# GpSimd's writes and reads of the destination map move to steps without a gather, and a fifth dense tile stands between the two edge stretches

## The chip, the cores and the metric

One core of one Trainium2 chip. The metric is device microseconds for one execution, the median of several runs. The profile is one execution of its own.

## The reference, cut to what matters

Two graph layers over 50,000 nodes of 128 features and 12,500 edges, all in float32. `dst` is sorted; `src` is random.

```python
h = relu(layernorm(x))
neigh = segment_sum(h[src], dst)              # 12,500 gathered rows
u = neigh + segment_sum(e, dst)
out = relu(u @ W1 + b1) @ W2 + b2 + h         # W1: 128 x 512
x = x + layernorm(out) * gamma + beta         # layer 0
h = relu(layernorm(x))
m = silu(concat(h[src], e) @ mw1 + mb1)       # messages
agg = segment_sum(m, dst)
x = x + h + silu(concat(h, agg) @ uw1 + ub1) @ uw2 + ub2    # layer 1
```

A node that is nobody's destination has u = 0 and agg = 0. Its row needs neither edge sum: that is a dense row.

## The kernel before

Rows are handled in tiles of 896 (7 groups of 128). Three kinds of tile go through one pipeline:

- SRC (14 tiles): the rows x[src] of 896 edges, gathered by GpSimd. They give the edge sums of layer 0 and, as h1 rows, the message inputs of layer 1.
- DST (14 tiles): the rows x[dst] of 896 edges, gathered by GpSimd, with the edge sums of layer 0 added through the hidden layer (`hidden` and `aggregate`, four chunks each).
- DENSE (56 tiles): all 50,000 rows in order, loaded whole by SyncE's queue, computed as though no edge ended there, and stored to `out`. The rows that are destinations are written over at the end.

`plan` (L52) writes the order of the 84 tiles by hand: `first` is 14 SRC with 9 DENSE among them (positions 0 to 22), `gap` is 4 DENSE (23 to 26), `second` is DST and DENSE in turn (27 to 54), and `rest` is 29 DENSE (55 to 83). Each engine runs one `step(t)` for every step s, in order. Tile q is gathered or loaded in step q-3, its first statistics are taken by VectorE in step q, ScalarE makes h from them (L952, "h(q)") in step q. Later steps finish it: VectorE adds y in step q+7 (L1341), SyncE stores it in step q+8 (L793). A position of `plan` and the number of a step thus go together. No engine skips ahead: what is issued in step s stands in its queue in front of all of step s+1.

GpSimd (step at L857) has four jobs:

- Gathers (L871). For a SRC or DST tile at s+3 it waits for h(s-1), since the buffer of x has a ring of four, and issues seven indirect DMAs.
- Map writes (L886). Layer 1 needs for each edge the row in which its source node's h1 stands, if that source is also a destination. A table in DRAM holds that row by node. It is written in 14 sets of seven indirect DMAs, before it is first read. `SLOTS` (L99 to L103) says in which steps: in every step whose own tile is DENSE, one set, behind the gather of that step where it has one, and two in the last. That is steps 2, 5, 7, 10, 12, 15, 17, 20, 22, 23, 24 and 25, and sets 12 and 13 in step 26. Of these, 5, 10, 15, 24 and 26 hold a gather too.
- Map reads (L902). 14 sets of seven, one in each step whose tile is DST: 27, 29, ..., 53. A copy to `slot_of_src` follows one step later (L929).
- Later: the replacement of message rows (L922) and the scatter of layer 1's rows for destinations to `out` (L545).

ScalarE in a step: h (L952), the second normalisation (L983), h1 of the tile four back (L1037), each seven instructions; for a DENSE tile five back the copy `h1T` (L972) and `silu` (L1020); for DST tiles the four chunks of the hidden layer (L964), chunks 0 and 1 in the step two ahead of the tile, 2 and 3 in the step one ahead. Chunk 3 stands behind `silu`.

The end of the kernel: from step MSG0 = 57 the 14 message tiles, from step UPD0 = 73 the 14 update tiles run beside the last DENSE tiles. For update tile n SyncE loads its inputs (L446, L454, L459) in `update_sync`, TensorE and ScalarE work it, VectorE adds it (L476, "UY n") in step UPD0+n+3, SyncE stores it in the step after (L465), GpSimd loads it (L531) and scatters it in the next steps (L545). In SyncE's queue the load of x for tile s+3 (L743) waits for h(s-1) and stands ahead of the store of y (L793) and of `update_sync`. The last load of x is in step 80 (tile 83).

Of the kernel before, what the change touches and what calls it, by code (L numbers as in the profile page):

```python
# [37 lines left out]
G = 7  # L38
GR = G * P
# [5 lines left out]
NEWTON = (3 / 8) ** 0.2  # L45
PAIRS = (G + 1) // 2
BETWEEN = 9

SRC, DST, DENSE = "src", "dst", "dense"


def plan(n_edge_groups, n_dense_groups):  # L52

    between = BETWEEN
    first = []
    for n in range(n_edge_groups):
        first.append(SRC)
        first += [DENSE] * ((n + 1) * between // n_edge_groups - n * between // n_edge_groups)
    gap = [DENSE] * 4
    second = [DST, DENSE] * n_edge_groups  # L60
    rest = [DENSE] * (n_dense_groups - between - n_edge_groups - 4)
    kinds = first + gap + second + rest
    msg = len(first + gap + second) + 2
    return kinds, [], len(first), msg, msg + n_edge_groups + 2
# [18 lines left out]
def gnn_program(nc, x, e, src_t, dst_t, prev_t, keys, after, ident, edge_no, edge_row, w1, b1, w2, b2, gamma, beta,  # L83
# [4 lines left out]
    NG = NT // G  # L88
# [7 lines left out]
    MEET = src_span + 1  # L96
    MEET1 = MSG0 + NG + 3
    TICKS = max(UPD0 + NG + 7, NQ + 9)
    SLOTS = {}  # L99
    for q in range(NQ):  # L100
        if kinds[q] == DENSE and len(SLOTS) < NG - 1:
            SLOTS[q] = [len(SLOTS)]
    SLOTS[max(SLOTS)].append(NG - 1)  # L103
    assert max(SLOTS) < min(q for q in range(NQ) if kinds[q] == DST)
    LAST_DST = max(q for q in range(NQ) if kinds[q] == DST)

    def is_kind(q, *which):
# [62 lines left out]
    with ctx:  # L170
# [183 lines left out]
        htd_t = sem("h1_dst_transposed")  # L354
        htd_done = sem("h1T_dst_done")
        htd_stored = sems("h1T_dst_stored", 2)
        zd_stored = sems("x1_dst_stored", 2)
        hid_mm = sem("hid_mm")
        hid_act = sem("hid_act")
        agg_mm = sem("agg_mm")  # L360
# [72 lines left out]
        def update_sync(sp, t):  # L433
            i, n, there = update(t)
            if there:
                if n == 0:
                    for k in range(2):
                        sp.wait_ge(htd_stored[k], 16 * (NG // 2))
                        sp.wait_ge(zd_stored[k], 16 * (NG // 2))
                if n >= 4:  # L440
                    sp.wait_ge(uy_mm, i - 3)
                else:
                    k = NG - 4 + n
                    sp.wait_ge(msum_done, k + 1)
                    sp.wait_ge(msg_stored[k % 4], 16 * (k // 4 + 1))
                sp.dma_start(UHT[n % 4], ht_d[i]).then_inc(uh_in[n % 4], 16)  # L446
            i, n, there = update(t, 2)
            if there:
                if n >= 4:
                    sp.wait_ge(um_done, i - 3)  # L450
                else:
                    sp.wait_ge(msum_done, NG - 3 + n)
                sp.wait_ge(msum_stored[n % 4], ring4(n))
                sp.dma_start(UA[n % 4], sum_d[1, i]).then_inc(ua_in[n % 4], 16)  # L454
                if n >= 4:
                    sp.wait_ge(uy_done, i - 3)
                else:
                    sp.wait_ge(mt_done, NG)
                sp.dma_start(UZ[n % 4][:], group_rows(zd_d, i * GR)).then_inc(uz_in[n % 4], 16)  # L459
# [266 lines left out]
        def _(sp):  # L726
# [9 lines left out]
            def step(t):  # L736
# [43 lines left out]
                    sp.dma_start(group_rows(to, t.at(lambda q: number(q) * GR, 5)), H1[(s - 5) % 2][:]).then_inc(h1_stored[(s - 5) % 2], 16)  # L780
                if is_kind(s - 5, DST):
                    n = number(s - 5)
                    sp.dma_start(group_rows(zd_d, t.at(lambda q: number(q) * GR, 5)), Z[(s - 5) % 4][:]).then_inc(zd_stored[n % 2], 16)
                if is_kind(s - 7, DST):
                    n = number(s - 7)
                    sp.wait_ge(htd_done, t.at(lambda q: number(q) + 1, 7))
# [58 lines left out]
        def _(pool):  # L845
# [10 lines left out]

            def step(t):  # L857
                s = t.s
                if is_kind(s + 3, SRC, DST):
                    n = count(s + 3, SRC, DST) - 1  # L860
                    index = SRCI if kinds[s + 3] == SRC else DGI
                    if n >= 2:
                        pool.wait_ge(x_gathered[n % 2], t.at(lambda q: 16 * G * ((count(q, SRC, DST) - 1) // 2), -3))
                    pool.tensor_copy(IX[n % 2][:], index[:, bass.ds(t.at(lambda q: number(q) * G, -3), G)]).then_inc(index_done, 1)
                    if s >= 1:
                        pool.wait_ge(h_done, t.at(lambda q: q + 1, 1))
                        pool.wait_ge(x_beta, t.at(lambda q: q + 1, 1))
                    pool.wait_ge(index_done, t.at(lambda q: count(q, SRC, DST), -3))
                    take_waits(pool)
                    for u in range(G):  # L870
                        pool.indirect_dma_start(  # L871
                            out=X[(s + 3) % 4][:, u, :], out_offset=None, in_=x,
                            in_offset=bass.IndirectOffsetOnAxis(ap=IX[n % 2][:, u:u + 1], axis=0),
                            bounds_check=last_node, oob_is_err=False).then_inc(x_gathered[n % 2], 16)
                for n in SLOTS.get(s, ()):
                    if n == 0:
                        pool.wait_ge(ready, 1)
                        pool.wait_ge(slots_cleared, 16)
                    if n >= 2:
                        pool.wait_ge(slots_set[n % 2], 16 * G * (n // 2))  # L880
                    pool.tensor_copy(MX[n % 2][:], LIX[:, n * G:(n + 1) * G]).then_inc(map_index_done, 1)
                    pool.tensor_copy(MV[n % 2][:], ROW[:, n * G:(n + 1) * G]).then_inc(map_index_done, 1)
                    pool.wait_ge(map_index_done, 2 * (n + 1))
                    take_waits(pool)
                    for u in range(G):
                        pool.indirect_dma_start(  # L886
                            out=slot_d, out_offset=bass.IndirectOffsetOnAxis(ap=MX[n % 2][:, u:u + 1], axis=0),
                            in_=MV[n % 2][:, u:u + 1], in_offset=None,
                            bounds_check=last_node, oob_is_err=False).then_inc(slots_set[n % 2], 16)
                if is_kind(s, DST):  # L890

                    n = number(s)
                    if n == 0:
                        for k in range(2):
                            pool.wait_ge(slots_set[k], 16 * G * (NG // 2))
                    pool.tensor_copy(MX[n % 2][:], SRCI[:, bass.ds(t.at(lambda q: number(q) * G), G)]).then_inc(map_index_done, 1)
                    if n >= 2:
                        pool.wait_ge(slot_kept, t.at(lambda q: number(q) - 1))
                    pool.wait_ge(map_index_done, t.at(lambda q: 2 * NG + count(q, DST)))
                    take_waits(pool)  # L900
                    for u in range(G):
                        pool.indirect_dma_start(  # L902
# [4 lines left out]
                if there:  # L907
# [12 lines left out]
                    for u in range(G):  # L920
# [2 lines left out]
                            out=MH[n % 4][:, u, :], out_offset=None, in_=hd_d,  # L923
                            in_offset=bass.IndirectOffsetOnAxis(ap=IX[n % 2][:, u:u + 1], axis=0),
                            bounds_check=last_edge, oob_is_err=False).then_inc(over[n % 4], 16)
                if is_kind(s - 1, DST):
                    n = number(s - 1)
                    pool.wait_ge(slots_got[n % 2], t.at(lambda q: ring(q, 16 * G), 1))
                    pool.tensor_copy(SLOT[:, bass.ds(t.at(lambda q: number(q) * G, 1), G)], MV[n % 2][:]).then_inc(slot_kept, 1)  # L929
                update_pool(pool, t, last_node)  # L930

            run(pool, step, -3, TICKS, loops)
# [6 lines left out]
        def _(act):  # L939
            act.wait_ge(ready, 1)  # L940

            def step(t):
# [61 lines left out]
                if there:  # L1004
# [4 lines left out]
                        act.wait_ge(mm_done, i - 1)  # L1009
                    act.copy(HD[:, n % 2, :], PS[1][:, 0:GR]).then_inc(mh_done, 1)  # L1010

                if is_kind(s + 2, DST):
                    hidden(0, -2)

                if is_kind(s - 5, DENSE):
# [2 lines left out]
                    if n >= 2:  # L1018
                        act.wait_ge(y_mm, t.at(lambda q: number(q) - 1, 5))
                    act.activation(flat(S1[n % 2]), PS[0][:, 0:GR], ACT.Silu, bias=UB[:, 0:1], scale=1.0).then_inc(silu_done, 1)  # L1020
                if is_kind(s + 1, DST):
                    hidden(3, -1)
                if is_kind(s + 2, DST):
                    hidden(1, -2)

# [31 lines left out]
        def _(pe):  # L1057
# [17 lines left out]
            def step(t):  # L1075
# [18 lines left out]
                def aggregate(c, back):  # L1094

                    if c == 0:
                        if number(s - back) >= 1:
                            pe.wait_ge(g_done, t.at(lambda q: q - 1, back))
                        bias(pe, PS[3], 0)
                    pe.wait_ge(hid_act, t.at(lambda q: number(q) * HC + c + 1, back))  # L1100
                    for u in range(G):
# [56 lines left out]
                if is_kind(s - 5, DST):  # L1158
                    pe.wait_ge(h1_done, t.at(lambda q: q + 1, 5))
                    pe.wait_ge(silu_done, t.at(lambda q: count(q, DENSE), 5))  # L1160
                    for u in range(G):
                        ins = pe.transpose(PS[0][:, u * P:(u + 1) * P], H1[(s - 5) % 2][:, u, :], ID[:])
                    ins.then_inc(htd_t, 1)
# [57 lines left out]
        def _(dve):  # L1221
# [39 lines left out]
            def step(t):  # L1261
# [41 lines left out]
                for j in range(PAIRS):  # L1303
# [4 lines left out]
                    if j == 3 and exists(s - 4):  # L1308
                        dve.wait_ge(mul_done, t.at(lambda q: q + 1, 4))
                        dve.wait_ge(x_beta, t.at(lambda q: q + 1, 4))  # L1310
                        if s >= 8:
                            dve.wait_ge(h1_done, t.at(lambda q: q + 1, 8))
                            if is_kind(s - 8, DST):
                                dve.wait_ge(zd_stored[number(s - 8) % 2], t.at(ring, 8))
                            if is_kind(s - 8, DENSE):
                                dve.wait_ge(y_done, t.at(lambda q: number(q) + 1, 8))
                        dve.tensor_tensor(Z[s % 4][:], W[s % 4][:], XB[s % 4][:], ALU.add).then_inc(z_done, 1)
# [81 lines left out]
```

## Time and profile before

| what | us |
|---|---|
| median of 3 runs | 1213.82 (1211.94 to 1219.68) |
| the profiled execution | 1211.17 |
| its span, first to last instruction | 1208.6 |
| what lies around the span | 2.6 |

The profile shows the profiled execution. A step of a view is not marked as such: the row L1242 is the first instruction of a step on VectorE, a row of L952 is h of the step's tile.

### The profile page before, as it was taken

Reading aid. Unit: us, or ns where it says so; the run is one execution under the profiler, and the core shown is the slowest. Engines: PE = TensorE matmul, PEld = TensorE weight load, DVE = VectorE, ACT = ScalarE, POOL = GpSimd, SP = SyncE. Lnnn points to the kernel's source line nnn. Section 1 sums busy time; section 2 is a strip of 40 time slices with the busy share of each in tenths; the row PEclk is TensorE's granted clock in tenths of the full one; section 3 lists DMA queues with packets and bytes.
Section 4 is the critical chain, followed back from the end, with each engine's and each line's share of the span. In section 5 each row is a group of like instructions: output and inputs, shape, how many; then the busy total and the mean of one; then the engine's idle time right before and its main releaser. Section 6 shows DMA issues by size and latency. Waiting matters only on the chain. (4 is left out here: it accounts for less than half of the span.)

```text
span 1208.6 us, 14254 instructions
## 1 busy us (share of the span) xinstructions
PE 792.5 (66%) x3728; PEld 510.7 (42%) x3728; DVE 937.0 (78%) x2369; ACT 896.4 (74%) x2004; POOL 748.1 (62%) x808
## 2 busy tenths in 40 slices
PE   2221444544278597878887874488888767799990
PEld 1110232322145264655565552255555334556650
DVE  3689889888997467888788879989999877677510
ACT  0376878878898487889889888699999766677540
POOL 5758586787287777677776700588886000477764
PEclk9985666666689798999999986699999989999996
DMA  5457564646332133333443334757876546676741
GB/s 151 158 165 186 143 222 153 204 162 176 130 111 58 42 112 120 126 114 116 166 141 112 103 149 144 261 172 264 293 251 234 155 181 203 224 281 234 238 168 58
DMA packets 77615, 201.84 MB, mean 167 GB/s; under 512 B 20430, under 2 KB 23367, under 8 KB 77533
## 3 DMA queue, kind: packets, MB, share of 16 engines
q1 hardware_dynamic: 57596, 174.99, 42.1%
q0 software_dynamic: 19936, 25.93, 8.2%
q8 instruction: 30, 0.49, 0.2%
q14 instruction: 53, 0.43, 0.1%
HBM read 110.54 MB, written 96.64 MB: 171 GB/s over the span
## 5 line engine op out<-in xcount | busy, mean ns | idle before, releaser
L952 ACT ACTIVATE work<-x_in,minus_mean_rstd,rstd 128x128 f32<-128x128 f32 x588 | 235.0, 482 | 121.1 <-DVE minus_mean_rstd L1258 121.0
L871 POOL DMA_INDIRECT x_in<-in_x,gather_index x196 | 218.7, 1116 | 60.0 <-issue 60.0
L1037 ACT ACTIVATE h<-x,minus_mean_rstd,rstd 128x128 f32<-128x128 f32 x588 | 234.8, 486 | 0.0
L983 ACT ACTIVATE work<-work,minus_mean_rstd,rstd 128x128 f32<-128x128 f32 x588 | 234.7, 483 | 0.0
L1185 PE MATMUL ps<-h1T,UW 128*128 128x512 f32 x224 | 122.7, 679 | 122.6 <-ACT h1T L972 122.4
L293 DVE BATCH_NORM_STATS2 stats<-x_in 128x6 f32<-128x256 f32 x336 | 141.1, 424 | 28.7 <-DMA x_in<-in_x,gather_index 28.7
L1341 DVE TENSOR_TENSOR y<-ps,x 128x896 f32<-128x896 f32 x56 | 60.6, 1082 | 114.6 <-PE ps L1142 101.0
L886 POOL DMA_INDIRECT slot_of_node_scratch<-map_value,map_index x98 | 123.1, 1256 | 27.8 <-issue 27.8
L922 POOL DMA_INDIRECT msg_h<-h_dst_scratch,gather_index x98 | 121.2, 1236 | 27.9 <-issue 27.9
L902 POOL DMA_INDIRECT map_value<-slot_of_node_scratch,map_index x98 | 111.6, 1139 | 33.1 <-issue 33.1
L293 DVE BATCH_NORM_STATS2 stats<-work 128x6 f32<-128x256 f32 x336 | 125.9, 415 | 0.0
L1091 PE MATMUL ps<-uT,W 128*128 128x512 f32 x224 | 102.1, 581 | 31.7 <-ACT hidden L964 31.7
L293 DVE BATCH_NORM_STATS2 stats<-x 128x6 f32<-128x256 f32 x336 | 119.2, 417 | 2.9
L1185 PEld LDWEIGHTS ps<-h1T,UW 128*128 128x128 f32 x224 | 45.9, 227 | 178.1 <-ACT h1T L972 142.4
L1111 PE MATMUL ps<-ident,work 128*128 128x128 f32 x98 | 24.6, 429 | 131.8 <-ACT hidden L995 131.8
L1142 PEld LDWEIGHTS ps<-UW,silu 128*128 128x128 f32 x784 | 97.7, 194 | 15.9 <-issue 1.8
L1138 PE MATMUL ps<-h,ident 128*128 128x512 f32 x224 | 103.9, 588 | 0.0
L1142 PE MATMUL ps<-UW,silu 128*128 128x128 f32 x784 | 97.4, 277 | 0.0
L1298 DVE TENSOR_TENSOR work<-work,gamma_row 128x896 f32<-128x896 f32 x84 | 91.0, 1083 | 4.8 <-ACT work L983 4.7
L1102 PE MATMUL ps<-W,hidden 128*128 128x128 f32 x784 | 93.5, 277 | 0.0
L972 ACT COPY h1T<-ps 128x896 f32<-128x896 f32 x56 | 49.8, 890 | 57.4 <-PE ps L1155 35.9
L1102 PEld LDWEIGHTS ps<-W,hidden 128*128 128x128 f32 x784 | 89.7, 192 | 5.2 <-issue 5.2
(131 smaller groups left out, 1476.5 us busy)
## 6 DMA issues: line engine op xcount, KB each, us to landing
x_in<-in_x SPq DMA_DIRECT2D x56, 448.0 KB, 4.6
out<-y SPq DMA_DIRECT2D x56, 448.0 KB
same_key_row<-same_key_scratch SPq DMA_DIRECT2D x22, 448.0 KB, 6.2
sumT_scratch<-sumT SPq DMA_DIRECT2D x22, 448.0 KB, 5.1
uT<-sumT_scratch SPq DMA_DIRECT2D x22, 448.0 KB, 5.4
e_in<-in_e SPq DMA_DIRECT2D x14, 448.0 KB, 5.3
eT_scratch<-hidden SPq DMA_DIRECT2D x14, 448.0 KB, 3.2
vT_scratch<-vT SPq DMA_DIRECT2D x14, 448.0 KB, 3.7
```

The lines of the kernel that those rows point to most:

```text
L293: return dve.bn_stats(st[:, which, 2 * j:2 * j + 2, :].rearrange("p t k -> p (t k)"), paired(rows, j))
L871: pool.indirect_dma_start(out=X[(s + 3) % 4][:, u, :], out_offset=None, in_=x, in_offset=bass.IndirectOffsetOnAxis(ap=IX[n % 2][:, u:u + 1 ...
L886: pool.indirect_dma_start(out=slot_d, out_offset=bass.IndirectOffsetOnAxis(ap=MX[n % 2][:, u:u + 1], axis=0), in_=MV[n % 2][:, u:u + 1], i ...
L902: pool.indirect_dma_start(out=MV[n % 2][:, u:u + 1], out_offset=None, in_=slot_d, in_offset=bass.IndirectOffsetOnAxis(ap=MX[n % 2][:, u:u ...
L922: pool.indirect_dma_start(out=MH[n % 4][:, u, :], out_offset=None, in_=hd_d, in_offset=bass.IndirectOffsetOnAxis(ap=IX[n % 2][:, u:u + 1], ...
L952: ins = act.activation(W[s % 4][:, u, :], X[s % 4][:, u, :], ACT.Relu, bias=nb[:, 0, u:u + 1], scale=rs[:, 0, u:u + 1])
L983: ins = act.activation(W[(s - 2) % 4][:, u, :], W[(s - 2) % 4][:, u, :], ACT.Identity, bias=nb[:, 1, u:u + 1], scale=rs[:, 1, u:u + 1])
L1037: ins = act.activation(H1[q % 2][:, u, :], Z[q % 4][:, u, :], ACT.Relu, bias=nb[:, 2, u:u + 1], scale=rs[:, 2, u:u + 1])
L1102: ins = pe.matmul(PS[3][:, u * P:(u + 1) * P], HD[:, c, u * P:(u + 1) * P], W2[:, c, :], start=False, stop=(c == HC - 1), skip_group_check ...
L1138: pe.matmul(PS[2][:, lo:hi], ID[:], flat(H1[(s - 6) % 2])[:, lo:hi], start=False, stop=False, skip_group_check=True)
L1142: ins = pe.matmul(PS[2][:, u * P:(u + 1) * P], S1[n % 2][:, u, :], U2[:], start=False, stop=True, skip_group_check=True)
L1185: ins = pe.matmul(PS[0][:, lo:hi], UW[:, 0, :], flat(HT[number(s - 5) % 2])[:, lo:hi], start=True, stop=True)
```

## The change

- `plan`: `gap` has 5 DENSE instead of 4, `rest` 28 instead of 29. `BEYOND` = 14 leaves the pattern of `second` as it was. The first DST is at 28, `second` ends at 55. MSG0 becomes 58, UPD0 74; the number of tiles stays 84, so the last load of x stays in step 80.
- Map writes: only in steps that issue no gather (the tile at s+3 is DENSE), and written ahead of the gathers in the step. Sets 0 to 13 fall in steps 2, 4, 7, 9, 12, 14, 17, 19, 20, 21, 22, 23, 24, 26. The first gather of a DST tile is in step 25, the second in step 27.
- Map reads (`GETS`): in steps without a gather from 28 on: 28, 30, ..., 52 and 53. Relative to the first DST this is as before (it was a step without a gather then too), but for the last set, which comes one step earlier.
- The stores of x1 for DST tiles count on four semaphores instead of two, with the same wait for the same store.
- ScalarE: chunk 3 of `hidden` stands ahead of `silu` instead of behind it. A step has both only where the next tile is DST and the tile five back is DENSE: now steps 27, 29, 31 (the DST tiles stand at even positions now).
- TensorE: the waits of `aggregate` and of the transposes of DST tiles are written for a general pattern; for this pattern they ask for what was already asked.

```diff
+BEYOND = 14
+GAP = 5
...
-    gap = [DENSE] * 4
-    second = [DST, DENSE] * n_edge_groups
-    rest = [DENSE] * (n_dense_groups - between - n_edge_groups - 4)
+    gap = [DENSE] * GAP
+    second = []
+    for n in range(n_edge_groups):
+        second.append(DST)
+        second += [DENSE] * ((n + 1) * BEYOND // n_edge_groups - n * BEYOND // n_edge_groups)
+    rest = [DENSE] * (n_dense_groups - between - BEYOND - GAP)
...
-    SLOTS = {}
-    for q in range(NQ):
-        if kinds[q] == DENSE and len(SLOTS) < NG - 1:
-            SLOTS[q] = [len(SLOTS)]
-    SLOTS[max(SLOTS)].append(NG - 1)
-    assert max(SLOTS) < min(q for q in range(NQ) if kinds[q] == DST)
+    FIRST_DST = kinds.index(DST)
+    free = [q for q in range(FIRST_DST - 1) if kinds[q + 3] == DENSE]
+    SLOTS = {q: [] for q in free}
+    for n in range(NG):
+        SLOTS[free[max(n - (NG - len(free)), 0)]].append(n)
+    free = [q for q in range(FIRST_DST - 1, MSG0) if kinds[q + 3] == DENSE and q not in SLOTS]
+    GETS = dict(zip(free, range(NG)))
+    assert len(GETS) == NG
...
-        zd_stored = sems("x1_dst_stored", 2)
+        zd_stored = sems("x1_dst_stored", 4)
...
+                for n in SLOTS.get(s, ()):
...
                 if is_kind(s + 3, SRC, DST):
                     n = count(s + 3, SRC, DST) - 1
...
-                for n in SLOTS.get(s, ()):
...
-                if is_kind(s, DST):
-
-                    n = number(s)
+                if s in GETS:
+                    n = GETS[s]
...
-                if is_kind(s - 1, DST):
-                    n = number(s - 1)
-                    pool.wait_ge(slots_got[n % 2], t.at(lambda q: ring(q, 16 * G), 1))
-                    pool.tensor_copy(SLOT[:, bass.ds(t.at(lambda q: number(q) * G, 1), G)], MV[n % 2][:]).then_inc(slot_kept, 1)
+                if s - 1 in GETS:
+                    n = GETS[s - 1]
+                    pool.wait_ge(slots_got[n % 2], 16 * G * (n // 2 + 1))
+                    pool.tensor_copy(SLOT[:, n * G:(n + 1) * G], MV[n % 2][:]).then_inc(slot_kept, 1)
...
+                if is_kind(s + 1, DST):
+                    hidden(3, -1)
                 if is_kind(s + 2, DST):
                     hidden(0, -2)
...
                     act.activation(flat(S1[n % 2]), PS[0][:, 0:GR], ACT.Silu, bias=UB[:, 0:1], scale=1.0).then_inc(silu_done, 1)
-                if is_kind(s + 1, DST):
-                    hidden(3, -1)
...
-                            pe.wait_ge(g_done, t.at(lambda q: q - 1, back))
+                            pe.wait_ge(g_done, 1 + max(q for q in range(s - back) if kinds[q] == DST))
...
                     pe.wait_ge(silu_done, t.at(lambda q: count(q, DENSE), 5))
+                    if number(s - 5) >= 1:
+                        pe.wait_ge(htd_done, number(s - 5))
```

## Rows read from the trace of the kernel before

**Rows 1.** The page, busy time by engine.
```profile
PE 792.5 (66%) x3728; PEld 510.7 (42%) x3728; DVE 937.0 (78%) x2369; ACT 896.4 (74%) x2004; POOL 748.1 (62%) x808
```

**Rows 2.** A window: bounds, length; PE, PEld, DVE, ACT, POOL; clock, DMA, GB/s.
```profile
378.00:454.00 76.00, 58.34 (x304) 38.45 (x304) 42.57 (x111) 52.18 (x113) 58.34 (x70) 0.91 0.28 83
```

**Rows 3.** Waits in the stretch 378 to 454 us: total, times, longest.
```profile
DVE stats L293 <- DMA x_in<-in_x,gather_index: 17.0, 1, 17.0
ACT work L952 <- DVE minus_mean_rstd L1258: 13.5, 1, 13.5
DVE y L1341 <- DMA out<-y: 6.9, 1, 6.9
```

**Rows 4.** GpSimd's timeline, 321 to 410 us: start, length, instruction, idle before.
```profile
321.72 0.18 POOL L416 TENSOR_TENSOR sink<-ones 1x1 f32<-1x1 f32 x1 [22.67 <-ACT work L952]
322.06 1.07 POOL L871 DMA_INDIRECT x_in<-in_x,gather_index  x1 [0.15 <-issue]
...
400.51 1.05 POOL L871 DMA_INDIRECT x_in<-in_x,gather_index  x1 [0.49 <-issue]
...
409.35 0.20 POOL L929 COPY slot_of_src<-map_value 128x7 int32<-128x7 int32 x1
```

**Rows 5.** ScalarE's timeline: the starts of h(25) to h(32).
```profile
337.48 2.80 ACT L952 ACTIVATE work<-x_in,minus_mean_rstd,rstd 128x128 f32<-128x128 f32 x7 [1.33 <-DVE minus_mean_rstd L1258]
...
350.21 2.79 ACT L952 ACTIVATE work<-x_in,minus_mean_rstd,rstd 128x128 f32<-128x128 f32 x7
...
360.25 2.80 ACT L952 ACTIVATE work<-x_in,minus_mean_rstd,rstd 128x128 f32<-128x128 f32 x7
...
387.59 2.79 ACT L952 ACTIVATE work<-x_in,minus_mean_rstd,rstd 128x128 f32<-128x128 f32 x7
...
416.26 2.80 ACT L952 ACTIVATE work<-x_in,minus_mean_rstd,rstd 128x128 f32<-128x128 f32 x7 [13.52 <-DVE minus_mean_rstd L1258]
...
445.10 2.79 ACT L952 ACTIVATE work<-x_in,minus_mean_rstd,rstd 128x128 f32<-128x128 f32 x7
```

**Rows 6.** VectorE's timeline: the starts of steps 26 and 27.
```profile
331.47 0.19 DVE L1242 TENSOR_SCALAR chain<-stats 128x21 f32<-128x21 f32 x1
...
340.98 0.19 DVE L1242 TENSOR_SCALAR chain<-stats 128x21 f32<-128x21 f32 x1
```

**Rows 7.** The page's groups: count, busy, mean ns, idle before.
```profile
L293 DVE BATCH_NORM_STATS2 stats<-x_in 128x6 f32<-128x256 f32 x336 | 141.1, 424 | 28.7 <-DMA x_in<-in_x,gather_index 28.7
...
L1020 ACT ACTIVATE silu<-ps,UB 128x896 f32<-128x896 f32 x56 | 56.2, 1004 | 30.1 <-PE ps L1185 30.0
...
L972 ACT COPY h1T<-ps 128x896 f32<-128x896 f32 x56 | 49.8, 890 | 57.4 <-PE ps L1155 35.9
```

**Rows 8.** Two-input add or multiply on VectorE in 710 to 765, then in 322 to 378 us.
```profile
L1298 DVE TENSOR_TENSOR work<-work,gamma_row x5: 1086/1087/1089, 714.3 to 758.8; 128x896 f32<-128x896 f32 x5
...
L1298 DVE TENSOR_TENSOR work<-work,gamma_row x5: 1078/1080/1081, 326.3 to 372.4; 128x896 f32<-128x896 f32 x5
```

**Rows 9.** VectorE's timeline: UY 0, 4, 5, 6 and 13.
```profile
985.49 1.09 DVE L476 TENSOR_TENSOR e_in<-ps,msg_h 128x896 f32<-128x896 f32 x1 [1.87 <-PE ps L515]
...
1050.00 1.09 DVE L476 TENSOR_TENSOR e_in<-ps,msg_h 128x896 f32<-128x896 f32 x1 [1.87 <-PE ps L515]
...
1067.13 1.09 DVE L476 TENSOR_TENSOR e_in<-ps,msg_h 128x896 f32<-128x896 f32 x1 [1.86 <-PE ps L515]
...
1080.37 1.09 DVE L476 TENSOR_TENSOR e_in<-ps,msg_h 128x896 f32<-128x896 f32 x1 [1.85 <-PE ps L515]
...
1173.19 1.09 DVE L476 TENSOR_TENSOR e_in<-ps,msg_h 128x896 f32<-128x896 f32 x1 [1.87 <-PE ps L515]
```

**Rows 10.** SyncE's queue: the last load of x.
```profile
1047.02 0.33 SPq L743 DMA_DIRECT2D x_in<-in_x  x1
```

**Rows 11.** Waits in SyncE's queue, 420 to 450 us.
```profile
SPq L780 <- ACT h L1037: 21.5, 1, 21.5
```

**Rows 12.** GpSimd's timeline: the load of the last update tile.
```profile
1177.34 0.57 POOL L531 DMA_DIRECT2D e_in<-y_dst_scratch  x1 [2.40 <-DMA y_dst_scratch<-e_in]
```

More of the change, by code:

```diff
@@ L438, in update_sync @@
                         sp.wait_ge(htd_stored[k], 16 * (NG // 2))
-                        sp.wait_ge(zd_stored[k], 16 * (NG // 2))
+                    for k in range(4):
+                        sp.wait_ge(zd_stored[k], 16 * ((NG - k + 3) // 4))
                 if n >= 4:
@@ L782, in step @@
                     n = number(s - 5)
-                    sp.dma_start(group_rows(zd_d, t.at(lambda q: number(q) * GR, 5)), Z[(s - 5) % 4][:]).then_inc(zd_stored[n % 2], 16)
+                    sp.dma_start(group_rows(zd_d, t.at(lambda q: number(q) * GR, 5)), Z[(s - 5) % 4][:]).then_inc(zd_stored[n % 4], 16)
                 if is_kind(s - 7, DST):
@@ L858, in step @@
                 s = t.s
+                for n in SLOTS.get(s, ()):
+                    if n == 0:
+                        pool.wait_ge(ready, 1)
+                        pool.wait_ge(slots_cleared, 16)
+                    if n >= 2:
+                        pool.wait_ge(slots_set[n % 2], 16 * G * (n // 2))
+                    pool.tensor_copy(MX[n % 2][:], LIX[:, n * G:(n + 1) * G]).then_inc(map_index_done, 1)
+                    pool.tensor_copy(MV[n % 2][:], ROW[:, n * G:(n + 1) * G]).then_inc(map_index_done, 1)
+                    pool.wait_ge(map_index_done, 2 * (n + 1))
+                    take_waits(pool)
+                    for u in range(G):
+                        pool.indirect_dma_start(
+                            out=slot_d, out_offset=bass.IndirectOffsetOnAxis(ap=MX[n % 2][:, u:u + 1], axis=0),
+                            in_=MV[n % 2][:, u:u + 1], in_offset=None,
+                            bounds_check=last_node, oob_is_err=False).then_inc(slots_set[n % 2], 16)
                 if is_kind(s + 3, SRC, DST):
@@ L874, in step @@
                             bounds_check=last_node, oob_is_err=False).then_inc(x_gathered[n % 2], 16)
-                for n in SLOTS.get(s, ()):
[L876 to L889, printed above, removed]
-                if is_kind(s, DST):
-                    n = number(s)
+                if s in GETS:
+                    n = GETS[s]
                     if n == 0:
@@ L895, in step @@
                             pool.wait_ge(slots_set[k], 16 * G * (NG // 2))
-                    pool.tensor_copy(MX[n % 2][:], SRCI[:, bass.ds(t.at(lambda q: number(q) * G), G)]).then_inc(map_index_done, 1)
+                    pool.tensor_copy(MX[n % 2][:], SRCI[:, n * G:(n + 1) * G]).then_inc(map_index_done, 1)
                     if n >= 2:
-                        pool.wait_ge(slot_kept, t.at(lambda q: number(q) - 1))
-                    pool.wait_ge(map_index_done, t.at(lambda q: 2 * NG + count(q, DST)))
+                        pool.wait_ge(slot_kept, n - 1)
+                    pool.wait_ge(map_index_done, 2 * NG + n + 1)
                     take_waits(pool)
@@ L1313, in step @@
                             if is_kind(s - 8, DST):
-                                dve.wait_ge(zd_stored[number(s - 8) % 2], t.at(ring, 8))
+                                dve.wait_ge(zd_stored[number(s - 8) % 4], ring4(number(s - 8)))
                             if is_kind(s - 8, DENSE):
```

## The prediction

> **What bounds the kernel now.** I read the page first [rows 1]. VectorE is busy for 78% of the span, ScalarE for 74%: both lead, neither fills it. The page's chain of waits says nothing here (it ends in GpSimd's last scatters), so I cut the span into windows and looked for one in which all engines are less busy than in its neighbours. That is 378 to 454 us: VectorE 42.6 of 76 us, ScalarE 52.2 [rows 2]. The waits of that window [rows 3] name the reason: VectorE stood 17.0 us for a gathered x, ScalarE then 13.5 us for VectorE, and VectorE 6.9 us for a store of y. GpSimd's timeline shows why the gather was late [rows 4]. GpSimd idled 22.7 us in step 24 until h(23) was there, and then did eight sets without a rest, from 322.06 to 409.35 us: the gathers of DST tiles 27, 29 and 31, map writes 10 to 13 and map read 0. That is 87.3 / 8 = 10.9 us a set. The third gather (tile 31) began at 400.51, though h(27), its condition, was done at 360.25 + 2.8 = 363.05 [rows 4, 5]: 37 us late. Nowhere else is a gather late to a like degree: in the whole run VectorE waited 28.7 us for gathers [rows 7], so 17.0 of it is this one and 11.7 the two others together.
>
> **Part 1, the map writes.** Nothing is added or removed: 14 sets before and after. Three of the four sets that stood behind the first DST gather (10 to 12) now come ahead of it, where the idle 22.7 us and the added gap step (10.5, part 2) leave 33.2 us for 3 x 10.9 = 32.7. Only set 13 is left between the first and the second DST gather. From step 19 to step 27 GpSimd then has one set a step, 10.9 us against steps of 9.5 to 14 us, so it drifts by some us at most, where it was 37 us behind. The gather of the third DST (step 29) becomes free when h(28) is done, and its rows are wanted two to three steps later, over 20 us, for a set of 10.9 us. The stall goes. Its worth is not VectorE's 17.0 us: in this stretch ScalarE paces the steps, and it stood 13.5 us [rows 3]. I take **-13.5**; ends: 0 if something else holds h(30) by as much, and -17.0 - 4.8 = -21.8 if VectorE's whole stall counts and most of the 6.9 us for the store of y (without what TensorE would have cost it there, which I put at 2.1) goes too. I keep the store's wait. It comes from order: in step 32 SyncE stood 21.5 us for h1 of the first DST tile before it could store y of a gap tile [rows 11], and the new order has that same pair one step later.
>
> What else moves: in steps 4, 9 and 14 a map write now comes ahead of the gather of a later step, instead of in steps 5, 10 and 15. Gathers there start up to 10 us earlier or 4 us later, and VectorE did not wait for them. Nothing.
>
> A row against the move: with GpSimd idle (710 to 765 us) a two-input multiply of VectorE takes 1087 ns, and with GpSimd busy (322 to 378 us) 1080 ns [rows 8]. So more GpSimd work beside dense VectorE work costs VectorE nothing. The Trainium skill (GPSIMD Engine Reference, Specifications) says that GpSimd shares its SBUF interfaces with VectorE and contends with its instructions of two SBUF inputs; by that rule the moved sets would slow adds like these. This trace doesn't show it for indirect DMAs.
>
> **Part 2, the fifth gap tile.** One more step stands before the DST stretch, and one fewer beside the end. I compare ScalarE's steps [rows 5]. Before, step 25 (hidden chunks 0 and 1 and a dense tile's copy and silu) took 350.21 - 337.48 = 12.7, step 26 10.0. Steps 27 to 31 took 445.10 - 360.25 = 84.85, without the stall of 13.52 71.3: 14.3 a step. These five are dear because in each both the hidden layer and a dense tile five back are in work, and ScalarE and TensorE take turns. Now there are six of them (27 to 32, dense tiles 22 to 27), and ahead of them step 25 without the hidden chunks, at VectorE's pace (9.5 [rows 6] and 1.0 for a y: 10.5), and step 26 with chunks 0 and 1 but without copy and silu (12.7 - 0.9 - 1.0 = 10.8 [rows 7]). So 10.5 + 10.8 + 6 x 14.3 = 107.1 against 12.7 + 10.0 + 71.3 = 94.0: **+13.1**. Ends: +9.5 (a bare step on VectorE) and +16 (above 14.3 by what the dearest of the five, 402.74 to 387.59 = 15.2, stands over the mean, and as much again). That is 402.74 = 416.26 - 13.52.
>
> **Part 3, chunk 3 ahead of silu.** In three steps ScalarE does a chunk of 1.0 us while TensorE makes silu's input, instead of idling. At most 3 x 0.9 = 2.7; nothing where TensorE is the later of the two in the next step. I take **-1.3**; ends -2.7 and +1 (silu a little later for TensorE).
>
> **Part 4, the end.** UY 0 to UY 5 came at 985.49 to 1067.13, 16.3 us apart, the last of these gaps 17.1; UY 6 to UY 13 at 13.3 us [rows 9]. The change of pace falls on the last load of x at 1047.02 [rows 10]: as long as SyncE's queue has one, it waits for h(s-1) in front of the loads of the update tile. That load stays in step 80, and the update tiles come one step later, so one gap fewer has the slow pace: 17.1 - 13.2 = **-3.9**; ends -6 (two gaps near it) and 0. What follows UY 13 is as before, 1208.6 - 1173.2 = 35.4 us. GpSimd can follow: it waited 2.40 us for the last update tile's store [rows 12], and its earlier sets move ahead by the same gains.
>
> **No cost.** The map reads stand as before relative to the DST tiles, and the last one, a step earlier, is used in the message stage only. Four semaphores for the x1 stores and the rewritten TensorE waits ask for the same events. One more tick is a step in which only the last scatter runs, as the last one did before.
>
> **Sum.** -13.5 + 13.1 - 1.3 - 3.9 = -5.6. On the profiled execution: span 1208.6 - 5.6 = 1203.0, with the 2.6 around it 1205.6. That execution lies 2.65 below the median, so on the median 1213.8 - 5.6 = 1208.2.
>
> **Rivals.**
>
> *B, the stall is worth all of VectorE's wait and the added step is cheap.* Then -21.8 + 9.5 - 1.3 - 3.9 = -17.5: 1196.3. For it: VectorE leads on the page, and a delay of its chain may return in TensorE and SyncE later (the 6.9). Against: ScalarE's own wait was 13.5, and its steps before and after the stall were full.
>
> *C, slower: the transition is paced by ScalarE and TensorE in turn, and the stall hides in it.* Without the stall SyncE's h1 and y stores come no earlier relative to ScalarE, VectorE reaches y sooner and waits for the store for 6.9 more; the sixth dear step costs 16, and the end gives nothing: -13.5 + 6.9 + 16 = +9.4: 1223.2. It decides if the steps 27 to 32 take over 16 us each. For it: the wait of 21.5 us in SyncE's queue. Against: TensorE and ScalarE were both idle in the stall.
>
> *D, the change doesn't do what it says:* the third gather is late again, since GpSimd's sets of up to 11.5 us meet steps of 9.5. Then 13.1 - 1.3 - 3.9 = +7.9: 1221.7. Against: 22.7 us of idle stood ready.
>
> **How the numbers follow.** Forecast 0.55, B 0.23, C 0.12, D 0.10. A measurement tells about 1% from no change, here 12.1 us. B is beyond that by most of its width (0.20), the forecast by a little of its own range, -14 to +3 (0.05): faster 0.25. C and D lie at 8 to 9 and pass 12 with a third of their chance: slower 0.07. Same 0.68. The range goes from B (with 2 below it) to the point between D and C: 1194 to 1222.
>
> **What would show it.** Right: no wait of VectorE for a gather over 5 us after 300 us; GpSimd never behind h by more than a set at the third DST; ScalarE's six steps at 14 us; the first steady DST pair some 5 to 8 us earlier; four slow UY gaps instead of five. Wrong: such a gather wait (D); y waiting for stores over 10 us, or steps of 16 (C); the steady pairs over 12 us earlier than before (B).

## The result, and the profile after

The changed kernel takes 1208.35 us (median of 7 runs, 1206.38 to 1215.69) against 1213.82 before: a ratio of 0.9945, interval 0.992 to 0.9969. That is 6.7 us less on 1213.8, between 3.8 and 9.7, so the interval lies below no change, but the gain is under the 1% that the prediction took as the least that a measurement tells. The profiled execution took 1208.35, with a span of 1205.7, 2.9 below the span of before. Single executions of one kernel differ by up to 10 us (1206.38 to 1215.69 here), more than these two spans do. So what a change is worth goes by the ratios below, and the traces are used to find where the time is.

The page, busy time by engine, and the group of VectorE's first statistics (rows 1 and 7 of before answer to them):

```profile
PE 802.0 (67%) x3728; PEld 515.1 (43%) x3728; DVE 937.0 (78%) x2369; ACT 896.6 (74%) x2004; POOL 750.1 (62%) x808
...
L300 DVE BATCH_NORM_STATS2 stats<-x_in 128x6 f32<-128x256 f32 x336 | 141.0, 423 | 7.4 <-DMA x_in<-in_x,gather_index 7.4
```

All waits of VectorE for a gather are 7.4 us now, 28.7 before [rows 7]; none lies behind 300 us. The work is the same to 2 us on every engine but TensorE, which is busy for 9.5 us more at a lower mean clock (0.843 against 0.858).

GpSimd's timeline, at the instruction that stands ahead of each gather of a DST tile (first to fourth), with the idle time before it (compare rows 4):

```profile
330.11 0.18 POOL L423 TENSOR_TENSOR sink<-ones 1x1 f32<-1x1 f32 x1 [0.89 <-ACT work L959]
...
352.05 0.18 POOL L423 TENSOR_TENSOR sink<-ones 1x1 f32<-1x1 f32 x1 [0.18 <-POOL gather_index L887]
...
376.31 0.18 POOL L423 TENSOR_TENSOR sink<-ones 1x1 f32<-1x1 f32 x1 [1.94 <-ACT work L959]
...
405.12 0.18 POOL L423 TENSOR_TENSOR sink<-ones 1x1 f32<-1x1 f32 x1 [9.37 <-ACT work L959]
```

The third gather, 37 us late before [rows 4, 5], now waits 1.94 us for h, and the fourth 9.37: GpSimd is ahead again. The second is late by 2 us (h(26) was done at 347.31 + 2.79 = 350.10) and nobody waits for it.

ScalarE's timeline, the starts of h(25), h(26), h(28), h(29) and h(33), and VectorE's y of tile 22 (compare rows 5; h(33) now has the place that h(32) had, three tiles behind the second DST tile):

```profile
336.69 2.80 ACT L959 ACTIVATE work<-x_in,minus_mean_rstd,rstd 128x128 f32<-128x128 f32 x7 [1.27 <-DVE minus_mean_rstd L1267]
...
347.31 2.79 ACT L959 ACTIVATE work<-x_in,minus_mean_rstd,rstd 128x128 f32<-128x128 f32 x7
...
373.43 2.79 ACT L959 ACTIVATE work<-x_in,minus_mean_rstd,rstd 128x128 f32<-128x128 f32 x7
...
389.63 2.78 ACT L959 ACTIVATE work<-x_in,minus_mean_rstd,rstd 128x128 f32<-128x128 f32 x7
...
446.75 2.79 ACT L959 ACTIVATE work<-x_in,minus_mean_rstd,rstd 128x128 f32<-128x128 f32 x7
```

```profile
379.19 1.09 DVE L1350 TENSOR_TENSOR y<-ps,x 128x896 f32<-128x896 f32 x1 [8.52 <-PE ps L1149]
```

The stall of 13.5 us is gone, and yet h(33) starts at 446.75, where h(32) had started at 445.10: the junction (the steps in which the gap tiles give way to the DST stretch) is 1.65 us later as a whole than before. A new wait stands in it. VectorE waits 8.52 us for TensorE's y of tile 22, and step 28 of ScalarE takes 389.63 - 373.43 = 16.2 us.

The end: VectorE's UY 0, 3, 4, 5 and 13, and SyncE's last load of x (compare rows 9 and 10):

```profile
985.06 1.09 DVE L484 TENSOR_TENSOR e_in<-ps,msg_h 128x896 f32<-128x896 f32 x1 [1.86 <-PE ps L523]
...
1033.44 1.09 DVE L484 TENSOR_TENSOR e_in<-ps,msg_h 128x896 f32<-128x896 f32 x1 [1.86 <-PE ps L523]
...
1050.90 1.09 DVE L484 TENSOR_TENSOR e_in<-ps,msg_h 128x896 f32<-128x896 f32 x1 [1.87 <-PE ps L523]
...
1064.14 1.09 DVE L484 TENSOR_TENSOR e_in<-ps,msg_h 128x896 f32<-128x896 f32 x1 [1.72 <-PE ps L523]
...
1170.20 1.09 DVE L484 TENSOR_TENSOR e_in<-ps,msg_h 128x896 f32<-128x896 f32 x1 [1.86 <-PE ps L523]
```

```profile
1030.46 0.33 SPq L751 DMA_DIRECT2D x_in<-in_x  x1
```

From UY 3 to UY 4, the last slow gap, it is 17.5 us, and 13.2 from UY 4 to UY 5. There are four slow gaps, five before. From UY 0 to UY 13 it is 185.1 us, 187.7 before.

### The profile page after: what moved, and what is told of

Its sections match the earlier page's. It is cut to its first block and busy times, and to the rows that moved or that the text cites. A ratio compares the mean times of both kernels' runs of the same rounds, so it can differ in the third digit from the quotient of the medians.

```text
span 1205.7 us, 14255 instructions
## 1 busy us (share of the span) xinstructions
PE 802.0 (67%) x3728; PEld 515.1 (43%) x3728; DVE 937.0 (78%) x2369; ACT 896.6 (74%) x2004; POOL 750.1 (62%) x808
## 5 line engine op out<-in xcount | busy, mean ns | idle before, releaser
L894 POOL DMA_INDIRECT x_in<-in_x,gather_index x196 | 232.3, 1185 | 56.5 <-issue 56.5
L1194 PE MATMUL ps<-h1T,UW 128*128 128x512 f32 x224 | 126.5, 698 | 114.6 <-ACT h1T L979 114.6
L929 POOL DMA_INDIRECT msg_h<-h_dst_scratch,gather_index x98 | 130.1, 1327 | 27.9 <-issue 27.6
L878 POOL DMA_INDIRECT slot_of_node_scratch<-map_value,map_index x98 | 115.7, 1180 | 27.8 <-issue 27.8
L1149 PEld LDWEIGHTS ps<-UW,silu 128*128 128x128 f32 x784 | 100.8, 199 | 16.9 <-issue 3.6
L1145 PE MATMUL ps<-h,ident 128*128 128x512 f32 x224 | 107.8, 607 | 0.0
L1149 PE MATMUL ps<-UW,silu 128*128 128x128 f32 x784 | 100.2, 281 | 0.0
```

Of the source, the lines that this page charges most:

```text
L878: pool.indirect_dma_start(out=slot_d, out_offset=bass.IndirectOffsetOnAxis(ap=MX[n % 2][:, u:u + 1], axis=0), in_=MV[n % 2][:, u:u + 1], i ...
L894: pool.indirect_dma_start(out=X[(s + 3) % 4][:, u, :], out_offset=None, in_=x, in_offset=bass.IndirectOffsetOnAxis(ap=IX[n % 2][:, u:u + 1 ...
L929: pool.indirect_dma_start(out=MH[n % 4][:, u, :], out_offset=None, in_=hd_d, in_offset=bass.IndirectOffsetOnAxis(ap=IX[n % 2][:, u:u + 1], ...
L1145: pe.matmul(PS[2][:, lo:hi], ID[:], flat(H1[(s - 6) % 2])[:, lo:hi], start=False, stop=False, skip_group_check=True)
L1149: ins = pe.matmul(PS[2][:, u * P:(u + 1) * P], S1[n % 2][:, u, :], U2[:], start=False, stop=True, skip_group_check=True)
L1194: ins = pe.matmul(PS[0][:, lo:hi], UW[:, 0, :], flat(HT[number(s - 5) % 2])[:, lo:hi], start=True, stop=True)
```

## The experiments

All ratios are to the kernel before, run again beside each group of experiments (medians 1213.58 to 1215.85); us worked out from a ratio are on 1213.8. Lines of code are given by the changed kernel. "Steady pairs" are the steps behind the junction, where VectorE's steps are mostly 14.8 and 9.5 us in turn.

**1. The moved map writes without the fifth tile.**

```diff
-GAP = 5
+GAP = 4
```

> The changed kernel with a gap of 4: the map writes moved, no fifth tile. Theory (the late gather was worth ScalarE's 13.5 us, and the fifth tile costs about 15 at the junction and gives 4 back at the end): no gather wait over 5 us after 300 us, about 13 us under before, ratio 0.989, and some 7 us under the changed kernel. Rival 1 (the stall was worth VectorE's 17.0 us and the 6.9 for the store): ratio 0.982. Rival 2 (without the fifth tile the first DST gather is late or the first DST tiles wait for something else, and the stall is replaced): ratio 0.995 to 1.00, as the changed kernel or worse.

Measured: 1196.6 us, ratio 0.9857 (0.983 to 0.9883), 17.4 us less than before and 0.9945 - 0.9857 = 0.0088, 10.7 us, less than the changed kernel. ScalarE's starts of h(25), h(26) and h(32):

```profile
336.76 2.80 ACT L959 ACTIVATE work<-x_in,minus_mean_rstd,rstd 128x128 f32<-128x128 f32 x7 [1.29 <-DVE minus_mean_rstd L1267]
...
349.49 2.79 ACT L959 ACTIVATE work<-x_in,minus_mean_rstd,rstd 128x128 f32<-128x128 f32 x7
...
429.85 2.79 ACT L959 ACTIVATE work<-x_in,minus_mean_rstd,rstd 128x128 f32<-128x128 f32 x7
```

h(32) comes at 429.85 instead of 445.10 [rows 5], 15.3 us earlier: the stall of 13.5 and 1.7 more (0.7 that it had at h(25) already, the rest in the steps around the stall). In the steady pairs VectorE's steps start 14.9 to 16.7 us earlier, and the profiled span is 14.5 us shorter (1194.1). My value of 0.989 lies just above the interval and rival 1's 0.982 just below: the worth lies between them. Rival 2 is out. The store wait of y, 6.9 us before, stays at 5.6 us:

```profile
DVE y L1350 <- DMA out<-y: 5.6, 1, 5.6
```

So the gain comes without the fifth tile, and the fifth tile takes most of it back. This kernel also has the other edits of the change (chunk 3 ahead of `silu`, the semaphores, the last map read). They were not taken out here; experiment 3 finds nothing for chunk 3 in the kernel with five gap tiles.

**2. The fifth tile without the moved writes.**

```diff
-    gap = [DENSE] * 4
+    gap = [DENSE] * 5
...
-    rest = [DENSE] * (n_dense_groups - between - n_edge_groups - 4)
+    rest = [DENSE] * (n_dense_groups - between - n_edge_groups - 5)
```

> The kernel before with a gap of 5, map writes in its old steps. GpSimd then has 4 sets less between the second gather and the third than it had, and a step more of time. Theory: by counting 10.9 us a set from 330 us the second DST gather ends at 385, some 5 us late for step 30, and the third is in time; so the fifth tile alone takes away most of the stall, and the time is that of the changed kernel within 4 us: ratio to before 0.995 to 0.999. Rival (only the moved writes take the stall away): the stall of about 13 stays and the tile adds its own 11, ratio 1.007 to 1.01, with a gather wait over 10 us in the trace.

Measured: 1212.82 us, ratio 0.998 (0.9957 to 1.0003). VectorE's waits for gathers behind 322 us:

```profile
DVE stats L293 <- DMA x_in<-in_x,gather_index: 7.8, 1, 7.8
```

It is 7.8 us once, instead of 17.0 [rows 3]. The fifth tile alone takes away most of the stall, as the count of sets said, since it gives GpSimd one more step; it then costs about as much as it saves. With the fifth tile in place, the moved writes are worth 0.998 - 0.9945 = 0.0035, some 4 us, and the two intervals overlap. Without it they are worth 17.

**3. Chunk 3 behind silu again.**

```diff
-                if is_kind(s + 1, DST):
-                    hidden(3, -1)
                 if is_kind(s + 2, DST):
                     hidden(0, -2)
...
+                if is_kind(s + 1, DST):
+                    hidden(3, -1)
                 if is_kind(s + 2, DST):
                     hidden(1, -2)
```

> The changed kernel with chunk 3 of the hidden layer behind silu again, three steps concerned. Theory of the prediction: 1.3 us slower than the changed kernel, at most 2.7. Rival (TensorE's order sets those steps, ScalarE's order is nothing): no difference, the starts of h(27) to h(33) alike within 1 us.

Measured: 1205.81 us, ratio 0.9937 (0.9915 to 0.9958), not told apart from 0.9945. VectorE's step 29 takes 19.3 us in both kernels, and the six steps from there to the steady pairs are alike to 0.2 us. The order of the two on ScalarE is worth nothing that can be seen; the rival holds.

**4. The load of x behind the loads of the update tile.** In steps from UPD0 on, SyncE's wait for h(s-1) and its load of x stand behind `update_sync`.

```diff
-                if is_kind(s + 3, DENSE):
-                    if s >= 1:
...
+                if is_kind(s + 3, DENSE) and s < UPD0:
+                    load_x()
...
                 update_sync(sp, t)
+                if is_kind(s + 3, DENSE) and s >= UPD0:
+                    load_x()
                 update_store(sp, t)
```

> The changed kernel with SyncE's load of x behind the loads of the update tile in steps from UPD0 on. Theory (the slow gaps of the update tiles, 15 to 18 us, come from the wait for h that stands ahead of the update loads in SyncE's queue): the four or five slow gaps become 13 to 14 us, UY 13 comes some 10 to 14 us earlier, ratio to before 0.985. Rival (the slow gaps come from the traffic or the work of the tiles that still enter): the gaps stay at 15 to 18 us and the time is the changed kernel's within 3 us.

Measured: 1190.11 us, ratio 0.9802 (0.9775 to 0.9828), 17 us under the changed kernel. UY 0, 1, 4, 5 and 13:

```profile
978.12 1.09 DVE L484 TENSOR_TENSOR e_in<-ps,msg_h 128x896 f32<-128x896 f32 x1 [1.87 <-PE ps L523]
...
991.35 1.09 DVE L484 TENSOR_TENSOR e_in<-ps,msg_h 128x896 f32<-128x896 f32 x1 [1.87 <-PE ps L523]
...
1031.05 1.09 DVE L484 TENSOR_TENSOR e_in<-ps,msg_h 128x896 f32<-128x896 f32 x1 [1.83 <-PE ps L523]
...
1044.29 1.09 DVE L484 TENSOR_TENSOR e_in<-ps,msg_h 128x896 f32<-128x896 f32 x1 [1.85 <-PE ps L523]
...
1150.34 1.09 DVE L484 TENSOR_TENSOR e_in<-ps,msg_h 128x896 f32<-128x896 f32 x1 [1.86 <-PE ps L523]
```

Every gap is 13.2 or 13.3 us, though the same loads run and the same tiles enter; from UY 0 to UY 13 that is 12.9 us less than in the changed kernel, and UY 0 itself comes 6.9 us earlier. Two windows (bounds, length, PE, PEld, DVE, ACT, POOL busy, TensorE clock, DMA, GB/s) hold the four slow gaps of the changed kernel and the same four gaps here:

```profile
985.06:1050.90 65.84, 53.30 (x250) 32.38 (x249) 45.40 (x112) 43.52 (x96) 15.15 (x20) 0.95 0.64 226
```

```profile
978.12:1031.05 52.93, 48.95 (x250) 31.55 (x249) 45.10 (x112) 43.10 (x96) 17.48 (x19) 1.00 0.66 234
```

The engines do the same number of instructions on TensorE, VectorE and ScalarE, and the transfers run at 234 GB/s beside gaps of 13.2 us and at 226 beside the slow ones. This shows the mechanism of part 4 and rules traffic out: what made the gaps slow was a wait that stood in SyncE's queue ahead of the update tile's loads.

**5. Experiments 1 and 4 together** (`GAP = 4`, load of x last from UPD0).

> Gap of 4, map writes moved, and the load of x behind the update loads: the two gains seen so far together. If they are separate (junction and end), ratio 0.986 times 0.986 = 0.972, about 1180 us, and under each of the kernels that has one of them. If the end's pace is set by something that the gap tile feeds, under 0.978 is not reached.

Measured: 1178.29 us, ratio 0.9709 (0.9667 to 0.975). The two gains add: 0.9857 times 0.9802 / 0.9945 is 0.9715. Against experiment 4 the fifth tile costs 0.9802 - 0.9709 = 0.0093, 11 us, where there is no slow gap that it could shorten. With slow gaps it costs 10.7 (experiment 1). By part 4 these two should differ by 3.9; the intervals are too wide to tell.

**6. A gap of six** (`GAP = 6`).

> The changed kernel with a gap of 6. Theory (each gap tile costs one more dear step of 14 to 16 at the junction and turns one slow update gap of 17 into 13): some 10 to 12 us over the changed kernel, ratio to before 1.003 to 1.005. Rival (the fifth tile was dear because it put y of tile 22 behind the aggregate of the first DST tile, and a sixth, which puts it back, costs little): at most 5 us over the changed kernel, step 29 or 30 of VectorE under 15 us.

Measured: 1218.39 us, ratio 1.003 (1.0005 to 1.0055), 10.3 us over the changed kernel: the sixth costs what the fifth costs, in all. But the place differs. The steady pairs come 10 us later than in the changed kernel, while the fifth tile had moved them by 15 to 17 us against experiment 1, and VectorE's step 29 is 13.2 us here. So the rival is right that the sixth makes this step short again, and wrong in the price: at most 5 us was told. Behind the junction 3.7 us more are lost where the message stage begins (a step of 15.6 us, 11.9 in the changed kernel). There is one slow update gap fewer, but one of the three left takes 19.7 us, so UY 12 comes 13.9 us later than in the changed kernel. The end gives 2.8 of it back: the two spans differ by 11.1 us.

**7. y ahead of the first aggregate on TensorE.**

```diff
-                if is_kind(s, DST):
-                    aggregate(2, 0)
-
                 if is_kind(s + 1, DST):
                     hidden(2, -1)
...
                     ins.then_inc(y_mm, 1)
+
+                if is_kind(s, DST):
+                    aggregate(2, 0)
```

> The changed kernel with TensorE's aggregate chunk 2 behind the product for y in the step of a DST tile (three steps of the junction have both). Theory (the 19.3 us of step 29 come from y of tile 22 standing behind 42 products of the first aggregate): step 29 falls to 15 to 17 us, the kernel gains 2 to 3 us. Rival (the step is long because TensorE has that much to do at a low clock, in whatever order): the wait moves to the hidden chunks, no difference over 1 us.

Measured: 1209.87 us, ratio 0.9964 (0.9938 to 0.9989), no gain. VectorE's y of tile 22 waits less, but the step is 18.7 us:

```profile
380.01 1.09 DVE L1350 TENSOR_TENSOR y<-ps,x 128x896 f32<-128x896 f32 x1 [6.44 <-PE ps L1146]
```

My theory falls: this order is not what makes step 29 long.

**8. As experiment 5, with the load of x last from MSG0 on.**

> As e5_gap4_x_last, with the load of x last from the message stage on. Theory: in the message stage the steps are 12.3 us, VectorE's own work, and SyncE's order is hidden there; only the first steps of the update stage (16 and 19 us) may gain: 0 to 5 us under e5_gap4_x_last. Rival (message loads are late too): the 12.3 us steps stay but the step in which the message stage begins shortens by 3 or more.

Measured: 1176.77 us, ratio 0.9689 (0.9649 to 0.973), the lowest of all, 3.1% under before and 2.6% under the changed kernel. One step at the start of the update stage falls from 14.8 (experiment 5) to 11.9 us, the steps of 12.3 in the message stage stay. The difference to experiment 5 in time is inside both intervals.

**9. TensorE kept busy ahead of the junction.** The added products go to a PSUM tile that nobody reads at that time.

```diff
+                if s == 25:
+                    pe.wait_ge(sum_done, NG)
+                    pe.wait_ge(vt_out, NG)
+                    busy(60)
...
+                if s == 27:
+                    busy(8)
```

and 5, 16 and 12 more ahead of the other waits of steps 26 and 27.

> The changed kernel with 101 products that nobody reads (ident by ident, 128 columns), put where TensorE idled in steps 25 to 27. Theory (with five gap tiles TensorE has too little to do in steps 26 and 27, its granted clock is 0.50 between 364 and 370 us, where the first hidden chunk 3 and u of tile 22 run, and this makes step 29 the dearest): the clock is 1.00 from about 330 on, step 29 of VectorE falls from 19.3 to 15 or 16 us, the first steady pair comes 3 to 5 us earlier, ratio to before 0.991. Rival (the price of the fifth tile is work, whatever the clock): step 29 stays over 18, the time within 1 us of the changed kernel's or above.

Measured: 1207.36 us, ratio 0.9949 (0.9926 to 0.9973). The window 364 to 370 us, first of the changed kernel, then of this one with its y of tile 22, then of experiment 4 with its y (experiment 4 has the changed kernel's junction, without these products):

```profile
364.00:370.00 6.00, 5.42 (x8) 1.63 (x7) 5.69 (x14) 3.46 (x8) 4.93 (x5) 0.50 0.64 218
```

```profile
364.00:370.00 6.00, 5.31 (x24) 2.82 (x24) 4.71 (x11) 5.04 (x11) 4.85 (x7) 1.00 0.65 223
...
377.41 1.09 DVE L1366 TENSOR_TENSOR y<-ps,x 128x896 f32<-128x896 f32 x1 [6.67 <-PE ps L1161]
```

```profile
364.00:370.00 6.00, 4.07 (x11) 1.58 (x12) 4.60 (x11) 5.04 (x11) 5.15 (x5) 1.00 0.78 243
...
378.62 1.09 DVE L1355 TENSOR_TENSOR y<-ps,x 128x896 f32<-128x896 f32 x1 [6.67 <-PE ps L1154]
```

The clock is at 2.4 GHz where it was at 1.2, and y comes 1.8 us earlier (377.41 against 379.19), h(33) too (444.99 against 446.75). Step 29 is 18.4 us. So the low clock is 1.8 us of the fifth tile's price and no more, and the rival has the rest: step 29 stays over 18 us with the clock at its upper level.

Experiment 4 says the same without any added product. There the clock was at 0.50 earlier, from 356 to 362 us, and back at 1.00 in this window; step 29 is 18.9 us, y waits 6.67 us as here, and ScalarE's six steps from h(27) to h(33) take 85.7 us, as here, against 87.5 in the changed kernel. So the 0.50 in this window belongs to the execution that was profiled and not to every execution of this code: with five gap tiles the clock falls somewhere in these steps, and the place differs. The Trainium skill (TensorE: Matmul & The Clock Gate, Part 1) says that the clock follows how busy the engine has been. The traces agree as far as they go: from 352 to 370 us the clock is 1.00 throughout behind the filled steps, while in the changed kernel and in experiment 4 it falls to 0.50 in them. Why step 29 takes over 18 us at the upper level too stays open. It is 13.8 us with four gap tiles and 13.2 with six.

## Why the prediction came out, and where it did not

The sum was -5.6, the measurement -6.7 (3.8 to 9.7). The sign and the range held, and its two largest terms were too small by up to 4 us each, in opposite directions.

**Part 1, the writes.** The mechanism holds: GpSimd was behind by its own sets, the idle before the first DST gather took three of them, and the third gather now waits for h. The size was low: -13.5 told, -15.3 at h(32), -14.5 in the span and -17.4 (14.2 to 20.6) in the time of experiment 1. ScalarE's wait of 13.5 lies below all of these, since the steps around the stall lost time too. VectorE's wait of 17.0 lies at the upper side; the runs don't settle the value between the two. That the y store's wait stays was right (5.6).

**Part 2, the fifth tile.** This is the term that was furthest off. +13.1 was told for the junction. Measured, with h(33) at 446.75 against h(32) at 429.85 in experiment 1, it is +16.9. Of the 3.8 missed, 1.1 is step 26 (359.2 - 347.3 = 11.9, told 10.8), 1.7 the six dear steps (87.5 us, told 85.8), which is what the low clock cost in this execution (experiments 4 and 9 have 85.7), and 1.0 that the five steps of before are shorter without the stall than I took them to be. I had taken TensorE's part in these steps as given and had not asked for its clock.

**Part 3, chunk 3.** -1.3 was told, and no gain is seen (experiment 3).

**Part 4, the end.** -3.9 was told; the gap from UY 4 to UY 5 went from 17.1 to 13.2, and experiment 4 shows why. The other four slow gaps took together 1.3 us more in this execution (1050.90 - 985.06 = 65.8, and 81.6 - 17.1 = 64.5 before), so UY 0 to UY 13 gained 2.6.

**The sum.** The junction was told as -13.5 + 13.1 - 1.3 = -1.7 and came out at +1.65. UY 0 came 0.4 us earlier than before all the same. What gave this back is a place that I had at nothing: the beginning of the message stage. There VectorE's step before the first message tile took 15.6 us before and 11.9 after. TensorE's wait for the first replaced message rows fell from 9.8 to 5.9 us, first before, then after:

```profile
781.40 1.75 PE L1173 MATMUL ps<-ident,msg_h 128*128 128x128 f32 x7 [9.76 <-DMA msg_h<-h_dst_scratch,gather_index]
```

```profile
778.24 1.76 PE L1182 MATMUL ps<-ident,msg_h 128*128 128x128 f32 x7 [5.85 <-DMA msg_h<-h_dst_scratch,gather_index]
```

Of these 3.7 us the first steps of the update stage took 2.2 again. Every kernel with a gap of five has the step at 11.8 to 12.8 us, every other at 13.2 to 15.6. Why the parity of the gap should matter there stays open. So the forecast's closeness to the measured time is in part luck: errors cancelled, and the two traces themselves differ by 2.9 us only, with the profiled execution of before 2.65 us under its median. The text also told of a first steady pair 5 to 8 us earlier; that did not follow from its own -1.7, and VectorE's steady pairs came within 1.3 us of where they were before.

**No cost.** The map reads, the last one a step earlier, show no wait. A two-input multiply of VectorE takes 1078 ns (median) from 305 to 356 us with the added map writes beside it, 1080 and 1087 before [rows 8]. The rule on shared SBUF interfaces that the prediction names from the Trainium skill (GPSIMD Engine Reference, Specifications) is not seen here either.

**The rivals.** B is out on both counts: it put the stall at -21.8, where experiment 1 has -15.3 at h(32), and the tile at +9.5, where the junction has +16.9. C came nearer in the price of the added tile (16), but its sign is wrong: ScalarE's steps 27 to 32 are 14.6 us in the mean and not over 16 each, and the wait for the store of y did not grow (5.2 us, 6.9 before). D is out, since the third gather now waits for h.

## What to carry to other kernels

Two changes made together can hide each other: here a part worth 17 us and a part that costs 11 were measured as one of 7, and only a run of each by itself told them apart. When an engine idles in front of a backlog, move work into the idle time before you give it a step more, since every engine pays for the step. And in an in-order DMA queue look for a load that waits for compute in front of loads that others need now: putting one such load, with its waits, behind the others was worth 17 us here.

## What the runs showed of the hardware that was not expected

TensorE's clock at half rate in one dear step cost 1.8 us, not the 3 to 5 that I had put on it, and the gain of the kernel with the clock held up there can't be told from none (0.9949 against 0.9945). Where the clock falls differs between executions of the same code at the junction: 0.50 from 364 to 370 us in one trace, 1.00 in another.

The same loads, issued in another order, ran beside update tiles at 13.2 us a tile instead of 15 to 18 us, at 234 GB/s against 226: bandwidth was not what made the gaps slow.
